# Four weight products move from the ring of unit buffers to the bank of the transposes

**Profiler page.** How to read it: one execution, slowest core, us unless ns; L and a number is a source line. 1 busy time by engine, 2 the same in 40 slices (tenths; PEclk the granted TensorE clock), 3 DMA queues, 4 the chain that set the end, 5 groups by cost and what they waited for, 6 DMA issues and landing times.

```text
span 480.7 us, 9097 instructions
## 1 busy us (share of the span) xinstructions
PE 370.3 (77%) x2782; PEld 264.4 (55%) x2782; DVE 366.4 (76%) x895; ACT 321.6 (67%) x612; POOL 235.5 (49%) x340
## 2 busy tenths in 40 slices
PE   0977458999999999999898799775010899999960
PEld 0755335566666666666555532645000699999950
DVE  5587559999999999999995434499798238867771
ACT  1347416999999999999985545666520666777630
POOL 7458307555555555555220203100547728887773
PEclk9997856999999999999987999997655699999995
DMA  8507531667776677667839990000103968987400
GB/s 206 22 0 168 124 99 43 166 169 169 168 168 167 166 170 166 169 168 168 182 100 135 142 135 12 1 1 1 35 28 86 288 188 231 248 242 206 112 16 0
DMA packets 87084, 60.86 MB, mean 127 GB/s; under 512 B 16189, under 2 KB 79681, under 8 KB 87030
## 3 DMA queue, kind: packets, MB, share of 16 engines
q1 hardware_dynamic: 79814, 54.69, 52.2%
q0 software_dynamic: 2496, 4.29, 2.6%
q10 hardware_dynamic: 4720, 1.25, 1.3%
HBM read 35.90 MB, written 25.21 MB: 127 GB/s over the span
## 4 chain that ended last, share of the span: by engine, by line
DVE 50%; PE 20%; issue 11%; POOL 10%; ACT 5%; DMA 2%; POOLq 0%; DVEq 0%; SPq 0%; ACTq 0%
DVE big L1826 13%; DVE mxs L1803 12%; POOL out_dram L842 6%; DVE big L1856 5%; POOL fst L835 2%; PE ps L1608 2%; PE ps L1205 2%; PE ps L1413 2%; PE ps L1505 2%; PE ps L1510 2%; DVE arena L2234 1%; DVE u_sb L1865 1%; DVE arena L2238 1%; DVE gb L1674 1%; ACT big L959 1%
## 5 line engine op out<-in xcount | busy, mean ns | idle before, releaser
L1803 DVE TENSOR_REDUCE mxs<-ps 128x4 f32<-128x1024 f32 x64 | 74.0, 1217 | 6.7 <-PE ps L1240 6.7
L1826 DVE SCALAR_TENSOR_TENSOR big<-big,ps 128x1024 f32<-128x1024 f32 x64 | 74.0, 1215 | 3.6 <-ACT big L949 3.6
L949 ACT ACTIVATE big<-ps 128x1024 f32<-128x1024 f32 x64 | 62.4, 1028 | 9.3 <-PE ps L1378 9.1
L828 POOL DMA_INDIRECT sorted_rows<-proj,sl_i x32 | 32.9, 1027 | 51.4 <-issue 43.7
L842 POOL DMA_INDIRECT out_dram<-arena,fidx x46 | 46.7, 1014 | 15.8 <-issue 10.5
L1608 PE MATMUL ps<-arena,big 128*128 128x256 f32 x184 | 46.0, 395 | 0.6 <-ACT arena L1147 0.6
L747 POOL CAST mtok<-mxs 128x16 bf16<-128x16 f32 x16 | 3.1, 197 | 87.1 <-DVE mxs L1803 87.1
L1240 PE MATMUL ps<-arena 96*128 96x256 bf16 x256 | 39.5, 284 | 7.3 <-issue 4.7
L1620 PE MATMUL ps<-big,arena 128*128 128x128 f32 x368 | 44.8, 275 | 0.0
L1620 PEld LDWEIGHTS ps<-big,arena 128*128 128x128 f32 x368 | 42.9, 192 | 0.3 <-ACT arena L1156 0.3
L1856 DVE TENSOR_TENSOR big<-big,ps 128x1024 f32<-128x1024 f32 x32 | 37.8, 1216 | 2.4 <-PE ps L1400 2.4
(11 more groups left out here) (347 smaller groups left out, 856.7 us busy)
## 6 DMA issues: line engine op xcount, KB each, us to landing
big<-in_L_ffn_w_dram SPq DMA_DIRECT2D x42, 256.0 KB, 3.4
qk_parts<-proj SPq DMA_DIRECT2D x16, 384.0 KB, 2.8
arena<-qk_parts SPq DMA_DIRECT2D x32, 192.0 KB, 3.7
sorted_rows<-zrow SPq DMA_DIRECT2D x16, 266.0 KB, 5.8
arena<-qk_parts SPq DMA_DIRECT2D x32, 128.0 KB, 3.9
x_all<-sorted_rows SPq DMA_DIRECT2D x23, 133.0 KB, 3.1
sorted_rows<-zrow SPq DMA_DIRECT2D x2, 1263.5 KB, 25.6
sorted_rows<-zrow SPq DMA_DIRECT2D x2, 1197.0 KB, 22.0
```

The source lines that it names most:

```text
L949: nc.scalar.activation(W[par][:, n, :], src, ACT.Sin, scale=PI * (1 - 1e-6)).then_inc(sin_ready, 1)
L1803: nc.vector.tensor_reduce(mxs[:, b1 % 2, :, 2 * n:2 * n + 2], src, AX_X, ALU.max, negate=True).then_inc(unit_free, 1)
L1826: nc.vector.scalar_tensor_tensor(W[par][:, n, :], W[par][:, n, :], 10.0, f, ALU.add, ALU.mult).then_inc(unit_free, 1)
```

**Starting point.**

| What | Value |
|---|---|
| median of 3 runs | 485.62 us |
| lowest and highest run | 481.11 and 486.45 us |
| span of the profiled execution | 480.7 us |
| TensorE matmuls busy | 370.3 us, 77% |
| VectorE busy | 366.4 us, 76% |
| ScalarE busy | 321.6 us, 67% |
| GpSimd busy | 235.5 us, 49% |
| 240 to 245 us: TensorE and VectorE busy, granted clock | 3.81 and 4.97 us, 0.88 |
| 245 to 250 us | 5.00 and 4.25 us, 0.78 |
| 250 to 255 us | 4.27 and 3.65 us, 1.00 |
| 255 to 260 us | 4.44 and 3.34 us, 0.75 |
| 260 to 265 us | 5.00 and 2.67 us, 0.57 |
| 265 to 270 us | 4.56 and 3.88 us, 1.00 |

**Reference program.**

```python
# attention, per head n
dots = jnp.einsum('bnsq,bntq->bnst', qq, kq)
fid = dots / jnp.maximum(qn[..., :, None] * kn[..., None, :], EPS_COS)
qw = fid * (1.0 + 0.1 * jnp.sin(fid * jnp.pi))
cw = jnp.einsum('bnsd,bntd->bnst', Q, K) / np.sqrt(HD).astype(np.float32)
probs = jax.nn.softmax(RATIO * qw + (1.0 - RATIO) * cw, axis=-1)
heads = jnp.einsum('bnst,bntd->bnsd', probs, V)
attn = heads.transpose(0, 2, 1, 3).reshape(x.shape[0], x.shape[1], HID)
attn = attn @ Wo + bo
x1 = _layernorm(x + attn, g1, beta1)
# the later stage, whose weights the four products prepare
h = x1 @ W1 + b1
qm = h @ Wm + bm
qe = jnp.tanh(qm) * jnp.cos(qm * (jnp.pi / 4))
ha = qe @ Wqo + bqo
ff = ha @ W2 + b2
out = _layernorm(x1 + ff, g2, beta2)
# then, over the experts e
h = jax.nn.gelu(x_flat @ w1[e] + b1[e], approximate=False)
y = h @ w2[e] + b2[e]
out = out + jnp.where(sel, expert_w, 0.0)[:, None] * y
```

**Modification.** The weight units leave the list `units`, so the ring holds cosine, logit and maximum units alone. The four products write `tbank` instead, with two semaphores of their own (`w_ps` for made, `w_out` for drained). In the last batch but one, `weights_1` comes after the second cosine unit and `weights_2` after the product with V, and the turn of the maxima comes after two logit units; `weights_3` keeps its place in the last batch, and so does `weights_4`; in the last batch the first half of the product with V comes after the fourth cosine unit. GpSimd spreads the small weights one batch earlier, VectorE drains the first product between its weights and the second between its logits, and computes the means at the end of the last batch. A scratch array of an early stage moves to other memory.

```diff
@@ -292,6 +292,8 @@
         w_dve = sem("w_dve")
+        w_ps = sem("w_ps")
+        w_out = sem("w_out")
         inv_rec = sem("inv_rec")
@@ -409,12 +411,9 @@
                                                         ("log", 0, 2), ("max", 2, 0), ("max", 2, 1))]
-            elif b == NB - 2:
+            else:
                 units += [("cos", b, n) for n in sin_order]
-                units += [("log", b, 1), ("log", b, 0), ("log", b, 3), ("weights", b, 1), ("log", b, 2), ("weights", b, 2)]
-            else:
-                units += [("cos", b, 0), ("cos", b, 1), ("weights", b, 3), ("cos", b, 3), ("cos", b, 2)]
-                units += [("log", b, 1), ("log", b, 0), ("log", b, 3), ("log", b, 2), ("weights", b, 4)]
+                units += [("log", b, 1), ("log", b, 0), ("log", b, 3), ("log", b, 2)]
         unit_no = {k: i for i, k in enumerate(units)}
@@ -424,12 +423,9 @@
         def slot_of(kind, b, n):
...
-        def weights_unit(k):
-            return "weights", NB - 2 if k < 3 else NB - 1, k
-
         def weights_taken(eng, k):
-            eng.wait_ge(unit_free, by_dve[unit_no[weights_unit(k)]])
+            eng.wait_ge(w_out, k)
         def slot_free(eng, k):
@@ -704,7 +700,7 @@
             def root_out(hh):
...
                 r, n = inv[:, PARTS[hh], :], n2[:, PARTS[hh], :]
-                y = gb[:, 4, :, :].rearrange("p a n -> p (a n)")[:, lo * 2 * H:hi * 2 * H].rearrange("p (t h) -> p t h", h=2 * H)
+                y = late_s[:, 1024 + lo * 2 * H:1024 + hi * 2 * H].rearrange("p (t h) -> p t h", h=2 * H)
                 pool.wait_ge(inv_rec, hh + 1)
@@ -776,7 +772,7 @@
                     root_out(1)
-                if b == NB - 2:
+                if b == NB - 3:
                     spread_weights()
                 if last:
@@ -973,12 +969,14 @@
                     heads_out(b - 1)
-                if not last:
+                if b < NB - 2:
                     take_max(b + 1)
...
                 exp(b, par, 1)
+                if b == NB - 2:
+                    take_max(b + 1)
                 exp(b, par, 3)
@@ -1214,6 +1212,8 @@
             def bank_free(k, b):
...
                     pe.wait_ge(turn_out, turn_no[k, b])
+                if (k, b) == ("m", NB - 1):
+                    weights_taken(pe, 2)
             def turn_u(b):
@@ -1250,7 +1250,9 @@
             def weights_1():
...
                 pe.wait_ge(consts_ready, 31)
-                o = unit(*weights_unit(1))
+                pe.wait_ge(turn_out, turn_no["m", NB - 2] + 1)
+                pe.wait_ge(turn_out, turn_no["u", NB - 1] + 1)
+                o = tbank
                 for i in range(FC):
@@ -1258,18 +1260,19 @@
                     nc.tensor.transpose(o[:, 256 + i * 16:256 + i * 16 + NQ + 1], wqo9[:, i * P:(i + 1) * P], ident[0:NQ + 1, 0:NQ + 1])
-                nc.tensor.matmul(o[:, 320:321], wo_sb[:, :], bv_col[:, :], start=True, stop=True).then_inc(unit_ready, 1)
+                nc.tensor.matmul(o[:, 320:321], wo_sb[:, :], bv_col[:, :], start=True, stop=True).then_inc(w_ps, 1)
             def weights_2():
-                o = unit(*weights_unit(2))
+                o = tbank
                 weights_taken(pe, 1)
...
                     nc.tensor.transpose(o[:, (i - 2) * P:(i - 1) * P], w1_sb[:, i * P:(i + 1) * P], ident[:, :])
-                nc.tensor.matmul(o[:, 256:256 + NX], CE[:, 0:C], vecs[:, :], start=True, stop=True).then_inc(unit_ready, 1)
+                nc.tensor.matmul(o[:, 256:256 + NX], CE[:, 0:C], vecs[:, :], start=True, stop=True).then_inc(w_ps, 1)
             def weights_3():
-                o = unit(*weights_unit(3))
+                o = tbank
                 weights_taken(pe, 2)
+                pe.wait_ge(turn_out, len(turns))
                 pe.wait_ge(w_dve, 1)
@@ -1277,13 +1280,13 @@
                 nc.tensor.matmul(o[:, 0:P], b2_row[:, :], e9[:, :], start=False, stop=True)
-                nc.tensor.matmul(o[:, 320:320 + NE + 1], be2_cols[:, :], vecs_c[:, 0:NE + 1], start=True, stop=True).then_inc(unit_ready, 1)
+                nc.tensor.matmul(o[:, 320:320 + NE + 1], be2_cols[:, :], vecs_c[:, 0:NE + 1], start=True, stop=True).then_inc(w_ps, 1)
             def weights_4():
-                o = unit(*weights_unit(4))
+                o = tbank
                 weights_taken(pe, 3)
                 nc.tensor.matmul(o[:, 256:256 + NQ], be1_cols[:, :], wA[:, :], start=True, stop=True)
-                nc.tensor.matmul(o[:, 0:ZW], wBT[:, :], CE[:, :], start=True, stop=True).then_inc(unit_ready, 1)
+                nc.tensor.matmul(o[:, 0:ZW], wBT[:, :], CE[:, :], start=True, stop=True).then_inc(w_ps, 1)
@@ -1358,6 +1361,8 @@
                     pe.wait_ge(turn_out, turns_before[b])
+                    if last:
+                        weights_taken(pe, 2)
                     for s in range(2):
@@ -1435,33 +1440,37 @@
                 cos_unit(1)
+                if b == NB - 2:
+                    weights_1()
                 if last:
...
                 cos_unit(3)
-                if not first:
+                if not first and not last:
                     pv(b - 1, 1 - par, 0)
                 cos_unit(2)
+                if last:
+                    pv(b - 1, 1 - par, 0)
                 if not first:
                     pv(b - 1, 1 - par, 1)
-                if not last:
+                if b == NB - 2:
+                    weights_2()
+                elif not last:
                     turn_max(b + 1)
...
                 logit_unit(0)
+                if b == NB - 2:
+                    turn_max(b + 1)
                 logit_unit(3)
...
                     max_unit(b + 2, 2)
-                if b == NB - 2:
-                    weights_1()
                 logit_unit(2)
...
                     max_unit(b + 2, 0)
-                if b == NB - 2:
-                    weights_2()
                 if not first:
@@ -1700,48 +1709,48 @@
             def take_weights_1():
-                o = slot_of(*weights_unit(1))
-                dve.wait_ge(unit_ready, unit_no[weights_unit(1)] + 1)
+                dve.wait_ge(post_loaded, 16 * 21)
+                nc.vector.tensor_tensor(b2_row[:, :], b2_row[:, :], be1_bc[0:1, :], ALU.add)
+                o = tbank
+                dve.wait_ge(w_ps, 1)
                 nc.vector.tensor_tensor(vecs[:, NE + 1:NE + 2], o[:, 320:321], vecs[:, NE + 1:NE + 2], ALU.add)
...
                                       o[:, 256:256 + FC * 16].rearrange("p (c n) -> p c n", n=16)[:, :, 0:NQ + 1].unsqueeze(2).to_broadcast(
-                                          [P, FC, 4, NQ + 1])).then_inc(unit_free, 1)
+                                          [P, FC, 4, NQ + 1])).then_inc(w_out, 1)
             def take_weights_2():
-                o = slot_of(*weights_unit(2))
-                dve.wait_ge(unit_ready, unit_no[weights_unit(2)] + 1)
+                o = tbank
+                dve.wait_ge(w_ps, 2)
                 chain(nc.vector.tensor_copy(vecs_c[:, :], o[:, 256:256 + NX]))
-                nc.vector.tensor_copy(w1T[:, 2:4, :].rearrange("p c n -> p (c n)"), o[:, 0:256]).then_inc(unit_free, 1)
+                nc.vector.tensor_copy(w1T[:, 2:4, :].rearrange("p c n -> p (c n)"), o[:, 0:256]).then_inc(w_out, 1)
                 nc.vector.tensor_scalar(E0[:, 2:NX], vecs_c[:, 0:NE], cols[:, 1:2], None, ALU.mult)
...
             def take_weights_3():
-                o = slot_of(*weights_unit(3))
-                dve.wait_ge(unit_ready, unit_no[weights_unit(3)] + 1)
+                o = tbank
+                dve.wait_ge(w_ps, 3)
                 nc.vector.tensor_copy(CE[:, C:ZW], o[:, 256:256 + NX])
...
                 nc.vector.tensor_copy(wA[:, :], o[:, 272:272 + NQ])
-                nc.vector.tensor_copy(wBT[:, :], o[:, 0:P]).then_inc(unit_free, 1)
+                nc.vector.tensor_copy(wBT[:, :], o[:, 0:P]).then_inc(w_out, 1)
             def take_weights_4():
-                o = slot_of(*weights_unit(4))
+                o = tbank
                 weights_taken(dve, 3)
                 nc.vector.tensor_scalar(M1[:, :], CE[:, :], cols[:, 0:1], None, ALU.mult)
-                dve.wait_ge(unit_ready, unit_no[weights_unit(4)] + 1)
+                dve.wait_ge(w_ps, 4)
                 nc.vector.tensor_copy(side[:, :], o[:, 256:256 + NQ])
...
                     mb = nc.vector.tensor_copy(MB[r, i, :], o[r, 0:ZW])
-                mb.then_inc(unit_free, 1)
+                mb.then_inc(w_out, 1)
             def prepare_means():
-                dve.wait_ge(post_loaded, 16 * 21)
-                nc.vector.tensor_tensor(b2_row[:, :], b2_row[:, :], be1_bc[0:1, :], ALU.add)
                 nc.vector.tensor_reduce(mean_w[:, 0:1], wo_sb[:, :], AX_X, ALU.add)
@@ -1877,21 +1886,21 @@
                     weight(n)
+                    if b == NB - 2 and n == 1:
+                        take_weights_1()
                     if last and n == 1:
...
                 logits(1)
+                if b == NB - 2:
```

(7 more changed lines are left out.)

**After the run.** The kernel needs nearly the same time, 0.4% less.

| | before | after |
|---|---|---|
| median of 22 runs | 484.44 us | 482.82 us |
| lowest run | 481.11 us | 479.53 us |
| span of the profiled execution | 480.7 us | 481.1 us |
| that execution's own time | not on record | 482.85 us |

The ratio of the changed kernel to the one before is 0.996, with a 95% interval of 0.9942 to 0.9978. Of 484.44 us that is 1.9 us less, between 1.1 and 2.8 us. The two profiled spans stand the other way round (481.1 against 480.7 us), so neither profile alone can carry the result.

The account below looks back on a forecast made before the run. The prediction took TensorE to carry the last two batches: 2.35 us of fillable waits less some 0.5 us of new ones gave about 1.9 us, 483.7 us from the median, lowered to 483.4 us; range 479.8 to 486.6 us.

Parts of the forecast that it names:

- The first product fills 1.1 us of idle time: TensorE, last batch but one: about 1.1 us of the 2.15 us first product fills idle time behind the second cosine unit.
- The wait of 1.29 us ahead of the third product goes: TensorE at 255.56 us: its 1.29 us wait goes, as VectorE drains the second product some microseconds before the last batch.
- Some 0.5 us of new waits: Last two batches: new waits, such as a few tenths at the turn of the row maxima, take some 0.5 us back.
- ScalarE's steps come later in one batch and earlier in the next: ScalarE, last two batches: sine and exponential steps shift with the new waits, later in one batch, earlier in the next.
- Sum: 2.35 us less 0.5 us: TensorE, last two batches: 2.35 us of waits to fill, less some 0.5 us of new waits, gains about 1.9 us.
- The low clock can give or take one more: TensorE at 260 to 265 us: the low clock of 0.57 can add or take one more microsecond.
- The strongest way to be slower: Last batch but one: drains and extra product delay cosines and exponentials by 2.15 and 0.77 us, only 1.29 us returns: 487.2 us.

**Why the prediction was right.**

The forecast was a sum of 1.9 us of gain, lowered a little to 483.4 us, within 1%. The measured ratio of 0.996 (0.9942 to 0.9978) is 1.9 us of 484.44 us, and the median is 482.82 us. The time and the direction were right; one term of the sum was mis-sized, and the terms do not add up in the way the sum took them. That 1.9 us met 1.9 us is in good part luck: with the new waits as measured, the prediction's own sum is 2.35 us less 2.21 us, 0.14 us. The start of the sum, 485.62 us, was the median of three runs, and 22 runs gave 484.44 us.

- **The main cause.** The time comes with the new order of the last batch but one, in which the first weight product, the second, or both stand earlier. All five kernels that have the products in the transposes' bank, with one or both of them early, took 0.9938 to 0.996 of the kernel before. The old kernel with nothing but its zero fills started later gave 1.0003, the swap of the fourth cosine unit and the product with V alone 0.9998, and the new bank with the products at their old places 0.9979 (0.995 to 1.0007). With the products early but still in the ring the ratio was 0.9969 (0.994 to 0.9998), just clear of 1 and not apart from the 0.9979 of the bank alone. The bank lets the first product start without a slot, for which it still waited 0.83 us in the ring; what bank and place are each worth isn't settled. The means on VectorE and the spreading on GpSimd moved with the places in every kernel that gained and were not tested alone; in the profile of before neither holds anything up, as VectorE is idle for 1.21 us behind the means and the drain of the first product.
- **"The first product fills 1.1 us of idle time."** Seen in the trace: it starts at 241.66 us right behind the second cosine unit, and the waits of 0.74 and 0.32 us at 242 us are gone.
- **"The wait of 1.29 us ahead of the third product goes."** Seen too: the third product starts at 253.94 us without a wait.
- **"Some 0.5 us of new waits."** This step failed. The profile after has 0.66 us ahead of the turn of the maxima, which was foreseen as a few tenths, and 1.55 us ahead of the fourth cosine unit of the last batch, which was not foreseen at all: 2.21 us together. The sentence that ScalarE's steps come later in one batch and earlier in the next named the chain, but took its start in the last batch the wrong way round: the delayed exponentials put back the load of the sine's table from 253.84 to 255.19 us, and with it the first sine and the weight that frees the slot. The move of the first half of the product with V behind the fourth cosine unit laid more of that wait bare: in the kernel with the turn of the maxima at its old place it was 1.94 us, and 0.94 us with that product ahead again.
- **"Sum: 2.35 us less 0.5 us."** The two parts don't add. With the first product behind the first logit unit, and so without the filled idle time, the kernel still took 0.9943 (0.9921 to 0.9965) of the time before; with the second product late, and a wait of 1.55 us for its drain back, 0.9946 (0.9914 to 0.9977; 0.9963 by the medians with its two longest runs). Where one wait was taken away another grew: the slot wait ahead of the fourth cosine unit went from 1.55 to 1.94 us when the 0.66 us wait was removed by putting the turn of the maxima back to its old place, and to nothing when the wait for the drain came back. The idle time of TensorE in the stage (from the first cosine unit of the last batch but one to the last product with V), as length less busy time, was 2.9, 3.7, 3.4 and 2.9 us in the four profiles with both products late, and 2.8, 2.5, 2.7, 2.1 and 1.5 us in the five with one or both early in the bank: 0.9 us less on average, of a stage that is 2.3 us shorter on average (28.9 against 26.6 us). The same order of TensorE's work gave 2.9 and 3.7 us, so 0.9 us is a rough figure.
- **"The low clock can give or take one more."** It did more than that to the profiles. TensorE ran the same order of work in the profile of before and in the one with the later fills, and the stage took 28.55 and 29.60 us. The profile of before was a favourable one, which goes some way to explain that the pair of profiles shows 0.57 us where the runs show 1.9 us; its span of 480.7 us was taken in the prediction as a reason to forecast a little lower, and it told nothing of the median. Even the start of the stage lies between 239.32 and 243.32 us in the ten profiles. Its end is at 268.9 to 270.6 us in the four with late products and at 265.4 to 269.1 us in the five with early ones in the bank, 1.8 us earlier on average. Behind the stage the changed kernel's profile lost 1.1 us more on the way from the first scatter to the end (144.5 against 143.4 us).
- **The rest of the gain.** In the stage, busy time was 25.4 to 25.9 us in the four profiles with late products, and 23.8 to 25.1 us in the five with early ones in the bank, 1.4 us less on average for the same matmuls; the granted clock was 0.82 to 0.83 in the first and 0.82 (one) or 0.87 (four) in the others. The kernel with the early products in the ring had the lowest clock of all, 0.77, and 26.9 us busy in 29.55 us. That is one profile of each kernel, so whether the order itself keeps the clock up, or those profiles were lucky, stays open. Luck over whole runs doesn't explain the ratio: sorted by the granted clock of the whole run, the early kernels are shorter at each level. The table holds all runs but those of 531.67 and 736.28 us; those of the kernel before are the 80 timed beside the experiments.

| granted clock of the run | kernel before: runs, median us | five kernels with early products in the bank: runs, median us | difference |
|---|---|---|---|
| under 0.8825 | 36, 485.85 | 16, 483.74 | 2.11 |
| 0.8825 to 0.887 | 16, 485.22 | 13, 483.02 | 2.20 |
| 0.887 to 0.8905 | 6, 483.38 | 21, 481.87 | 1.51 |
| over 0.8905 | 22, 482.52 | 19, 481.09 | 1.43 |

The strongest way to be slower, at 487.2 us, did not come: the drains on VectorE shifted the exponentials, but the third product no longer waited for its weights.

**What to carry to other kernels.**

When TensorE's idle time is removed in a stage where three engines pass work round a ring, look for the chain that is second: its wait is read from the rows as well, by following what the moved drain holds up to the next slot. Price a set of waits on one path by what the second chain leaves, not by their sum; here two kernels that each removed only one of the two waits took 0.9943 and 0.9946 of the time before, as much as the kernels that removed both. A difference of under half a per cent is not to be sized from one pair of profiles here, when one order of work gave stages 1.05 us apart.

**What the runs showed of the hardware.**

The longer runs of this kernel are mostly those with a lower granted clock of TensorE. The kernel before took a median of 485.85 us in the runs with a granted clock under 0.8825 and 482.52 us in those over 0.8905, and over its 80 runs beside the experiments the clock lay between 0.876 and 0.896. Within the profiles the same 16 matmuls with V took 1.07 us at 2.4 GHz and 1.94 us at 1.2 GHz, and the low level came at other places of one and the same order of work: in the profile of before these matmuls, at 244.54 us, ran at the low level, and in that of the kernel which only starts its zero fills later, at 244.31 us, at the high one. The Trainium skill, "TensorE: Matmul & The Clock Gate", Part 1, says that the moment at which the clock changes depends on a phase that runs free of the kernel and so varies from run to run; these two profiles agree with it.
